# One table load per batch, 16-bit one-hots in pairs, a later wait and 3125-column convolutions in a four-layer graph network

### What is the reference?

```python
edge_index = jnp.stack([src, dst])                    # dst is sorted, src is random
# layer 1: softmax over the edges of a node, for 16 x 16 channels
ex = jnp.exp(e2 - seg_max[dst])
denom = jax.ops.segment_sum(ex, dst, num_segments=N)
ft = jax.ops.segment_sum(e1 * (ex / denom[dst]), dst, num_segments=N).sum(axis=1)
# layer 2: four convolutions with one weighted adjacency (widths 16, 128, 128, 16)
norm = dinv[src] * w * dinv[dst]
msg = norm[:, None] * (x @ W)[src]
x = jax.ops.segment_sum(msg, dst, num_segments=n) + b
```

### Which lines change?

Four parts. (1) The table holds 9 values for a batch side by side, and TensorE fetches them with one load instead of two. (2) Keys and column numbers are also kept as 16-bit values, and the one-hots of the histogram and of the sort are built from them with two streams interleaved as the innermost pair. (3) The wait for the last of the second scatters moves from the end of the softmax stage into the block of the division, which now works in two halves with a smaller scratch tile. (4) The strips are loaded, and multiplied, with 3125 instead of 3200 columns.

```diff
# record_keys
+            nc.vector.tensor_copy(m.iota_16[:, :, :], m.iota_row[:, :, None].to_broadcast([P, P, 2])).then_inc(keys, 1)
+            nc.vector.tensor_copy(m.lo_16[:, :, :], m.lo_f[:, :].rearrange("p (j s) -> p s j", j=NS)).then_inc(keys, 1)
+            nc.vector.tensor_copy(m.hi_16[:, :, :], m.hi_f[:, :].rearrange("p (j s) -> p s j", j=NS)).then_inc(keys, 1)
...
+def by_pair(t, s, n):
+    return t[:, bass.ds(s, 1), :].rearrange("p o (a t) -> p (o a) t", t=2)[:, :, None, :].to_broadcast([EP, NS // 2, n, 2])
+def in_pairs(m, n):
+    return m.iota_16[:, None, 0:n, :].to_broadcast([EP, NS // 2, n, 2])
# histogram and rank_and_scatter
-        hot_lo, hot_hi = sb("hot_lo", [EP, 2, NS, P], BF16), sb("hot_hi", [EP, 2, NS, NX], BF16)
+        hot_lo = sb("hot_lo", [EP, 2, NS // 2, P, 2], BF16)
+        hot_hi = sb("hot_hi", [EP, 2, NS // 2, NX, 2], BF16)
...
-                nc.vector.tensor_tensor(hot_lo[:, h], column(m.lo_f, s).to_broadcast([EP, NS, P]),
-                                        m.iota_row[0:EP, None, :].to_broadcast([EP, NS, P]), ALU.is_equal)
+                nc.vector.tensor_tensor(hot_lo[:, h], by_pair(m.lo_16, s, P), in_pairs(m, P), ALU.is_equal)
+                nc.vector.tensor_tensor(hot_hi[:, h], by_pair(m.hi_16, s, NX), in_pairs(m, NX), ALU.is_equal)
...
-                nc.vector.tensor_tensor(picked[:, :, :], found[h][:, :, :], hot_lo[:, h], ALU.mult).then_inc(chain, 1)
+                nc.vector.tensor_tensor(picked[:, :, :].rearrange("p (a t) l -> p a t l", t=2),
+                                        found[h][:, :, :].rearrange("p (a t) l -> p a t l", t=2),
+                                        hot_lo[:, h].rearrange("p a l t -> p a t l"), ALU.mult).then_inc(chain, 1)
...
-                        last = nc.tensor.matmul(next_ps[:, j * P:(j + 1) * P], hot_hi[:, h, j, :], hot_lo[:, h, j, :],
+                        last = nc.tensor.matmul(next_ps[:, j * P:(j + 1) * P], hot_hi[:, h, j // 2, :, j % 2],
+                                                hot_lo[:, h, j // 2, :, j % 2],
# adjacency
-                    m.table[0:1, bass.ds(n * BT, BT), 0], engines=[mybir.EngineType.PE], min_val=0, max_val=(WIDTH_SLOTS - 1) * P,
-                    skip_runtime_bounds_check_because=COUNTED)
-                ready = pe.value_load(m.table[0:1, bass.ds(n * BT + BT - 1, 1), 1], min_val=1, max_val=8 * NB)
+                    m.table[0:1, bass.ds(n, 1), :].rearrange("o n t -> o (n t)"), engines=[mybir.EngineType.PE], min_val=0,
+                    max_val=(WIDTH_SLOTS - 1) * P, skip_runtime_bounds_check_because=COUNTED)
+                ready = nc.s_assert_within(at[BT], 1, 8 * NB)
# soft_sums and attend
-            pool.wait_ge(ordered, 16 * NT)
...
+        @block.gpsimd
+        def _(pool):
+            pool.wait_ge(m.ordered, 16 * NT)
...
+            for b in (slice(0, half), slice(half, NB)):
# load_strip and convolve
-    sp.dma_start(m.strips[:, k % RING, :], m.near[k % NB, :, 0:NP]).then_inc(m.strip_in[k % RING], 16)
+    sp.dma_start(m.strips[:, k % RING, 0:N], m.near[k % NB, :, 0:N]).then_inc(m.strip_in[k % RING], 16)
...
-                for c in range(0, NP, 512):
-                    w = min(512, NP - c)
+                for c in range(0, N, 512):
+                    w = min(512, N - c)
```

More of the change, by code:

```diff
@@ L225, in histogram, with one_hots @@
         block = ctx.enter_context(nc.Block())
[L227 to L231, removed]
-                              m.iota_row[0:EP, None, :].to_broadcast([EP, NS, P]), ALU.is_equal)
-            return eng.tensor_tensor(hi[:, h], column(hi_f, s).to_broadcast([EP, NS, NX]),
-                                     m.iota_row[0:EP, None, 0:NX].to_broadcast([EP, NS, NX]), ALU.is_equal)
+        def one_hots(s, h):
+            nc.vector.tensor_tensor(hot_lo[:, h], by_pair(m.lo_16, s, P), in_pairs(m, P), ALU.is_equal)
+            return nc.vector.tensor_tensor(hot_hi[:, h], by_pair(m.hi_16, s, NX), in_pairs(m, NX), ALU.is_equal)
         @block.vector
@@ L241, in _ @@
                     dve.wait_ge(used_d[h], i + 1)
-                    one_hots(nc.vector, hot_lo, hot_hi, m.lo_f, m.hi_f, 2 * i + h, h).then_inc(hot_d[h], 1)
+                    one_hots(2 * i + h, h).then_inc(hot_d[h], 1)
             dve.wait_ge(counted, 1)
@@ L291, in _ @@
                     for j in range(NS):
-                        last = nc.tensor.matmul(by_dst[:, j * P:(j + 1) * P], hot_hi[:, h, j, :], hot_lo[:, h, j, :],
+                        last = nc.tensor.matmul(by_dst[:, j * P:(j + 1) * P], hot_hi[:, h, j // 2, :, j % 2], hot_lo[:, h, j // 2, :, j % 2],
                                                 start=False, stop=True, skip_group_check=True)
@@ L330, in rank_and_scatter @@
         block = ctx.enter_context(nc.Block())
-        def column(t, s):
-            return t[:, :].rearrange("p (j s) -> p j s", j=NS)[:, :, bass.ds(s, 1)]
         @block.sync
@@ L349, in one_hots @@
                 dve.wait_ge(counted[h], i + 1)
-                nc.vector.tensor_tensor(hot_lo[:, h], column(m.lo_f, s).to_broadcast([EP, NS, P]),
-                                        m.iota_row[0:EP, None, :].to_broadcast([EP, NS, P]), ALU.is_equal)
-                nc.vector.tensor_tensor(hot_hi[:, h], column(m.hi_f, s).to_broadcast([EP, NS, NX]),
-                                        m.iota_row[0:EP, None, 0:NX].to_broadcast([EP, NS, NX]), ALU.is_equal)
+                nc.vector.tensor_tensor(hot_lo[:, h], by_pair(m.lo_16, s, P), in_pairs(m, P), ALU.is_equal)
+                nc.vector.tensor_tensor(hot_hi[:, h], by_pair(m.hi_16, s, NX), in_pairs(m, NX), ALU.is_equal)
                 dve.wait_ge(row_in[h], (i + 1) * 32)
@@ L578, in _ @@
             dve.wait_ge(step, 5)
-            nc.vector.tensor_scalar(m.table[:, :, 0], tmp_i[:, :], float(P), None, ALU.mult)
-            nc.vector.tensor_scalar(m.table[:, :, 1], slot_i[:, :], 1.0, None, ALU.add)
+            nc.vector.tensor_scalar(m.table[:, :, 0:BT], tmp_i[:, :].rearrange("o (n t) -> o n t", t=BT), float(P), None, ALU.mult)
+            nc.vector.tensor_scalar(m.table[:, :, BT], slot_i[:, :].rearrange("o (n t) -> o n t", t=BT)[:, :, BT - 1], 1.0, None,
+                                    ALU.add)
         @block.tensor
@@ L1493, in soft_sums @@
         both = sb("both", [P, 2, 2, 2, 256])
-        rec2, row2 = sb("rec2", [P, NT, 2]), sb("row2", [P, NT], I32)
+        rec2, row2 = m.rec2, m.row2
         net_a, net_m = ([ps(f"{n}{k}", [P, 2, 256]) for k in range(sets)] for n in ("net_a", "net_m"))
@@ L1498, in soft_sums @@
         names = ("hot_t_s", "hot_s", "net_s", "arg_s", "mess_s", "tops_s", "exp_s", "both_s", "sums_s", "kept", "cleared",
-                 "ordered", "order_in")
-        (hot_t_s, hot_s, net_s, arg_s, mess_s, tops_s, exp_s, both_s, sums_s, kept, cleared, ordered,
+                 "order_in")
+        (hot_t_s, hot_s, net_s, arg_s, mess_s, tops_s, exp_s, both_s, sums_s, kept, cleared,
          order_in) = map(sem, names)
@@ L1523, in _ @@
                 pool.indirect_dma_start(m.slots2, bass.IndirectOffsetOnAxis(ap=row2[:, t:t + 1], axis=0),
-                                        rec2[:, t, :], None).then_inc(ordered, 16)
-            pool.wait_ge(ordered, 16 * NT)
+                                        rec2[:, t, :], None).then_inc(m.ordered, 16)
         def four(ap):
@@ L1655, in attend, with link @@
         sb, ps, sem = makers(nc, ctx, "att")
-        none, total = sb("none", [P, NB, 256]), sb("total", [P, NB, D])
+        half = NB // 2 + 1
+        none, total = sb("none", [P, half, 256]), sb("total", [P, NB, D])
         step = sem("step")
-        den, num = m.acc[:, :, 0:256], m.acc[:, :, 256:512]
         block = ctx.enter_context(nc.Block())
+        @block.gpsimd
+        def _(pool):
+            pool.wait_ge(m.ordered, 16 * NT)
         @block.vector
         def _(dve):
[L1664 to L1673, removed]
+            c = [0]
+            def link(ins):
+                c[0] = c[0] + 1
+                ins.then_inc(step, 1)
+                dve.wait_ge(step, c[0])
+            for b in (slice(0, half), slice(half, NB)):
+                den, num = m.acc[:, b, 0:256], m.acc[:, b, 256:512]
+                now = none[:, 0:b.stop - b.start, :]
+                link(nc.vector.tensor_scalar(now, den, 0.0, None, ALU.is_equal))
+                link(nc.vector.tensor_tensor(now, now, den, ALU.add))
+                link(nc.vector.reciprocal(now, now))
+                link(nc.vector.tensor_tensor(now, now, num, ALU.mult))
+                link(nc.vector.tensor_reduce(total[:, b, :], now.rearrange("q b (i o) -> q b o i", i=D), AX.X, ALU.add))
             nc.vector.tensor_tensor(m.x[:, :, :], m.x[:, :, :], total[:, :, :], ALU.add).then_inc(step, 1)
@@ L2171, in build @@
         m.pool_passed, m.pe_passed = ctx.enter_context(nc.semaphore("pool_passed")), ctx.enter_context(nc.semaphore("pe_passed"))
+        m.ordered = ctx.enter_context(nc.semaphore("ordered"))
```

(5 more changed lines are left out.)

### Where does the old version spend its time?

One profiled execution on the slowest core, in us unless ns is written; L12 is line 12 of the kernel. 1 busy time (PEld: TensorE's weight loads), 2 busy tenths in 40 slices (PEclk: granted clock), 3 DMA queues, 4 the chain that ended last, 5 costly groups with the idle time before them and its releaser, 6 DMA issues. The chain is left out here.

```text
span 8310.7 us, 115591 instructions
## 1 busy us (share of the span) xinstructions
PE 5961.2 (72%) x33540; PEld 4023.3 (48%) x33541; DVE 5902.4 (71%) x11328; ACT 1607.3 (19%) x2669; POOL 4333.8 (52%) x4124
## 2 busy tenths in 40 slices
PE   4444442564446888877999993545699899999999
PEld 3333331464444555544555552444344366666555
DVE  6766662753335999989999998777300288888898
ACT  0111111010002555541222211331000022222000
POOL 0577774877775777765777770000000277777000
PEclk9999998555557999998999995667899855555899
DMA  2222223321113333351111110121456411111000
GB/s 99 62 67 67 67 67 79 85 52 37 37 37 55 84 84 84 84 73 41 43 44 44 44 37 34 75 78 40 190 214 258 149 33 32 32 32 33 1 0 1
DMA packets 492486, 555.19 MB, mean 67 GB/s; under 512 B 130191, under 2 KB 395399, under 8 KB 478712
## 3 DMA queue, kind: packets, MB, share of 16 engines
q1 hardware_dynamic: 349464, 487.77, 18.1%
q0 software_dynamic: 131584, 43.10, 5.6%
q10 hardware_dynamic: 11232, 21.73, 0.9%
HBM read 456.14 MB, written 96.00 MB: 66 GB/s over the span
## 5 line engine op out<-in xcount | busy, mean ns | idle before, releaser
L1286 POOL DMA_INDIRECT sh_ring<-node,sh_idx x832 | 863.1, 1037 | 1776.5 <-DVE sh_idx L1956 1523.1
L1523 POOL DMA_INDIRECT slots<-sm_rec,sm_row x832 | 915.8, 1101 | 366.1 <-issue 284.5
L1286 POOL DMA_INDIRECT mx_ring<-node,mx_idx x832 | 854.6, 1027 | 319.4 <-issue 224.1
L921 POOL DMA_INDIRECT mid_ring<-typed,mid_idx x832 | 872.3, 1048 | 258.8 <-issue 253.3
L438 POOL DMA_INDIRECT slots<-rank_staged,rank_row_i x782 | 822.3, 1052 | 262.2 <-issue 246.2
L419 PE MATMUL rank_found<-rank_next_sb,rank_hot_hi_t 26*128 26x128 f32 x1568 | 367.3, 424 | 600.7 <-ACT rank_next_sb L401 595.6
L1633 PE MATMUL sm_sums<-sm_both,sm_hot 128*128 128x512 f32 x1664 | 786.4, 595 | 0.4 <-DVE sm_both L1554 0.2
L1126 PE MATMUL mid_sums<-mid_ring,mid_hot_d 128*128 128x17 f32 x1664 | 391.7, 375 | 450.4 <-DMA mid_ring<-typed,mid_idx 438.0
L698 PE MATMUL adj_sums<-adj_heavy,adj_hot 128*128 128x128 bf16 x4224 | 392.9, 270 | 387.6 <-issue 319.6
L419 PEld LDWEIGHTS rank_found<-rank_next_sb,rank_hot_hi_t 26*128 26x128 f32 x1568 | 341.3, 325 | 625.9 <-issue 619.1
L1126 PEld LDWEIGHTS mid_sums<-mid_ring,mid_hot_d 128*128 128x128 f32 x1664 | 383.4, 312 | 466.9 <-issue 466.9
(11 more groups left out here) (399 smaller groups left out, 12695.2 us busy)
## 6 DMA issues: line engine op xcount, KB each, us to landing
strips<-near SPq DMA_DIRECT2D x100, 1600.0 KB, 9.0
mx_far<-far_row SPq DMA_DIRECT2D x208, 256.0 KB
rank_key_row<-key_rows SPq DMA_DIRECT2D x98, 512.0 KB
near<-adj_whole SPq DMA_DIRECT2D x175, 256.0 KB, 2.0
sm_low<-low_row SPq DMA_DIRECT2D x208, 128.0 KB
sh_low<-low_row SPq DMA_DIRECT2D x104, 256.0 KB, 3.3
feat_t<-mid_out ACTq DMA_DIRECT2D x104, 204.0 KB
mx_feat<-feat_t SPq DMA_DIRECT2D x208, 102.0 KB
```

What stands on the lines that cost most here:

```text
L921: pool.indirect_dma_start(ring[:, n % DEEP, j, 0:D], None, m.typed, bass.IndirectOffsetOnAxis(ap=idx[:, t:t + 1], axis=0)).then_inc(gather ...
L1286: pool.indirect_dma_start(ring[:, n % AHEAD, j, :], None, table, bass.IndirectOffsetOnAxis(ap=idx[:, t:t + 1], axis=0)).then_inc(gathered[ ...
L1523: pool.indirect_dma_start(m.slots2, bass.IndirectOffsetOnAxis(ap=row2[:, t:t + 1], axis=0), rec2[:, t, :], None).then_inc(ordered, 16)
```

### How fast was the old version?

| | before |
|---|---|
| time, median of 3 runs (lowest to highest) | 8309.73 us (8301.92 to 8310.93) |
| the profiled execution: its time / its span | 8312.5 / 8310.7 us |
| TensorE busy / VectorE busy | 5961.2 (72%) / 5902.4 us (71%) |
| GpSimd busy / ScalarE busy | 4333.8 (52%) / 1607.3 us (19%) |
| mean granted TensorE clock | 0.808 |
| 5100 to 6080 us (mostly adjacency): TensorE / VectorE busy, clock | 552.43 / 591.90 us, 0.73 |
| 6080 to 6680 us (mostly convolutions): TensorE busy, clock | 539.59 us, 0.87 |

### What happened to the run time?

Faster: a run takes 2.6% less time than it did.

The kernel takes 8095.72 us (median of 8 runs, 8090.72 to 8101.92) where the kernel before takes 8308.76 us (median of 8 runs): a ratio of 0.9744 (95% interval 0.9733 to 0.9754), 213 us less. The profiled execution has a span of 8097.8 us and a mean granted clock of 0.746 (0.808 before).

What follows compares the result with a forecast made beforehand. Each stage was priced by its own limit: VectorE in the histogram, GpSimd's issue in the sort, TensorE's issue in the adjacency. Savings of 63 + 120 + 6 + 3 - 2 = 190 us gave 8120 us, range 8050 to 8195.

Steps and rivals of the forecast that it cites:

- the adjacency's register loads: Adjacency: TensorE's own issue sets the pace; merging two table loads saves about 0.7 us per batch, 120 us over 176.
- the strongest danger in the convolutions: Convolutions: TensorE's granted clock falling from 0.87 to 0.55 would add about 310 us, ending the kernel near 8430 us.
- a possible help in the adjacency: Adjacency: denser work may lift TensorE's clock and give some tens of us more.
- The histogram: Histogram: VectorE sets the pace; cheaper one-hots cut a stream from 1.65 to 1.0 us, about 63 us over 98 streams.
- The sort: Sort: GpSimd's own scatter issue sets the pace, only 15.7 us waits for VectorE's addresses; no gain expected.
- The small terms: Convolutions' 53-column last matmuls save about 6 us, the division's DMA drain about 3 us; added copies cost about 2 us.

### Why was the prediction right in its sum, and which steps of it failed?

The forecast was 8120 us, in a range from 8050 to 8195; measured were 8095.72 us.

**Main cause: the adjacency's register loads.** The forecast said that TensorE's own issue sets this stage's pace, that the two table loads of a batch fill much of it, and that merging them is worth about 0.7 us in each of 176 batches, 120 us. The stage fell by 120.9 of the 213 us, and with this part alone put into the kernel before, it took the same 657 us and the kernel 8194.63 us against 8319.08 beside it. The size was right, but not the step behind it. The load that disappeared took 293 ns, and the remaining one grew by 235: these long loads cost about 241 ns per value (1936 ns for 8 values that lie 8 bytes apart, 2171 for 9 side by side). Most of the gain came with the layout: packed side by side, every fourth row of nine values begins on a 16-byte boundary, and such a load takes 852 ns. With the same table shifted so that no row does, the stage lost 77 of its 121 us; with every row on a boundary it took 564.6 us and the kernel 8010.08 us. What the forecast reasoned from, one load fewer and less register work, is worth 44 us; the other 77 come from a layout that it didn't consider. That the two add up to its 120 us is luck.

The Trainium skill (Runtime: NRT & Kernel Launch, section Instruction fetch mechanics) gives about 200 ns per register, even for many at once, for register loads that the page describes as put in by the runtime and coming from HBM. This table lies in SBUF, so the figure is not one for this case: the slow loads' 241 ns per value come near it, the 852 ns for nine values on a boundary do not, and the measurement decides.

**TensorE's clock made no difference in these two stages.** The forecast named the clock as the strongest danger in the convolutions and as a possible help in the adjacency. The convolutions did not slow down (626.8 to 619.0 us), and their granted clock was 0.96 in both kernels (the 0.87 that the forecast read came from a stretch with the start of the next stage in it). In the adjacency the granted clock, a mean of the levels of 1.2 and 2.4 GHz, rose from 0.70 to 0.80, but the stage's pace did not hang on it. The timeline of the kernel before shows it (start, duration):

```profile
5854.09 2.74 PE L698 MATMUL adj_sums<-adj_heavy,adj_hot 128*128 128x128 bf16 x24 [2.60 <-issue]
5858.04 2.74 PE L698 MATMUL adj_sums<-adj_heavy,adj_hot 128*128 128x128 bf16 x24 [1.21 <-issue]
5862.46 1.55 PE L698 MATMUL adj_sums<-adj_heavy,adj_hot 128*128 128x128 bf16 x24 [1.69 <-issue]
5866.41 1.54 PE L698 MATMUL adj_sums<-adj_heavy,adj_hot 128*128 128x128 bf16 x24 [2.40 <-issue]
5870.83 2.74 PE L698 MATMUL adj_sums<-adj_heavy,adj_hot 128*128 128x128 bf16 x24 [2.88 <-issue]
```

Whether the 24 matmuls take 2.74 or 1.55 us, batches start 3.95 and 4.42 us apart in turn: the next load runs under the matmuls (one of 1929 ns starts at 5855.10 us), and only the issue chain sets the pace. Over the whole stage, the next batch started 4.37 us on average after one with long matmuls (over 2.2 us, 96 batches) and 4.51 us after one with short ones (under 1.7 us, 57 batches). The same comparison in the kernel after gives 3.59 and 3.81 us.

**The histogram: right mechanism, two sizes off.** VectorE set the pace, and the forecast took 1.65 us per stream before and 1.0 after, 63 us in all; measured were 54. Adding the durations of the two one-hots was wrong, since consecutive operations overlap: streams started 1.435 us apart before ((222.9 - 83.7) / 97) and 0.888 after ((166.7 - 80.6) / 97). Both numbers were too large, the first by more.

**The sort: the step that failed.** "I expect nothing from this stage", the forecast said, because GpSimd waits for almost nothing that VectorE makes. That wait did stay as it was (15.7 and 15.5 us), and yet the stage fell by 26.1 us: the 782 scatters themselves became shorter, 822.3 to 796.7 us. VectorE delays them without a semaphore, while its operations run beside them. All of the gain lies in the scatters that run beside its one-hots, three operations that follow one another without a pause: over the 962 ns of an undisturbed scatter, those that overlap the last of the three lost 62.6 us before and 36.3 us after. The records before have 46 scatters of 1.9 to 2.2 us there; after, the ordinary worst case is 1.3 to 1.4 us. When that last operation was given a two-input form that takes 1.21 instead of 0.73 us, these scatters lost 54.7 us, and the sort took 17 of the 26 us back. With this term at nothing, the histogram's 9 us too high and some smaller misses, the sum came to 190 us where 213 were measured.

The Trainium skill (SBUF — State Buffer, section Who interferes with whom) states that VectorE and GpSimd share one read and one write port to that memory, that an operation using both blocks the other engine until it ends, and that an operation with two inputs there takes only the reading one. The trace agrees: scatters that run into the scalar operation end 0.13 us or more behind it, while those that run into a two-input one end before it does, and only those that begin inside it wait for it (they end 0.84 us behind). It therefore did not follow, as was expected before that run, that the two-input form would be free.

**The small terms.** The convolutions gave 7.8 us (6 forecast); matmuls of 53 columns took 242 and 210 ns, where those of 128 took 274 and 273. The division gave 1.9 us (3 forecast): GpSimd issues its last scatter 14 us after the last sums (4906.4 against 4892.6 us), and only the wait for the end of the last transfer could move (the division began 6.0 us after that scatter before, 4.7 us after). The added copies cost nothing that is seen; the histogram even began 3.1 us earlier.

### What carries over to other kernels?

An engine's "issue" time can be a register load, and its price here went by values and by where they lie: look at the loads' own source line before merging or removing any, put the values side by side, and begin each row of a table that is read into TensorE's registers on a 16-byte boundary (here 564.6 against 733.8 us for the stage). An off-path VectorE operation can still cost time when GpSimd issues transfers beside it: compare the scatter's own duration (1052 against 1019 ns here), not only its wait. And take the pace of a loop from start to start, not from the sum of the durations of its operations.

### What was not expected of the hardware?

Nine four-byte values side by side are loaded into TensorE's registers in 852 ns from a 16-byte boundary, and in 2164 ns or more from 4, 8 or 12 bytes past one. In the kernel before, loads of 4 and 8 neighbouring values of another table took 334 and 590 ns. By these three figures a load costs about 260 ns for each started group of four values (an estimate; the record doesn't show where that other table begins, and 25 of its 364 loads by TensorE, between 1625 and 1733 us, took 1.1 to 1.25 us). Eight values 8 bytes apart took 1928 ns or more; no run tried spaced values on a known boundary.

The recorded clock can disagree with the matmuls. Over the sort, windows of before and then of after (us; busy times of PE, PEld, DVE, ACT, POOL; clock; DMA share; GB/s):

```profile
257.00:1326.00 1069.00, 453.96 (x2318) 408.66 (x2316) 709.18 (x2422) 123.42 (x192) 822.15 (x782) 1.00 0.24 65
```

```profile
200.00:1243.00 1043.00, 454.09 (x2319) 408.88 (x2317) 648.45 (x2420) 123.42 (x192) 796.38 (x782) 0.50 0.25 67
```

The record says 1.00 before and 0.50 after (the levels of 2.4 and 1.2 GHz), yet TensorE was busy 454 us in both, for nearly the same 2320 matmuls. The lower mean clock of the kernel after (0.746 against 0.808) is therefore no sign of slower matmuls in that stretch.
